# Residual adds of the scan stage moved from VectorE to TensorE and ScalarE

## The chip, the cores and the metric

The kernel runs on one core of one Trainium2 chip. The metric is the device time of one execution in microseconds (us), the median of several runs. A trace of one execution shows what each engine did: TensorE (PE; its weight loads are shown apart as PEld), VectorE (DVE), ScalarE (ACT), GpSimd (POOL), and SyncE (SP), which issues most transfers.

## The reference

Four sequences of 512 tokens with 128 channels in float32 pass through four sublayers with residuals: an RWKV block, an FFN, a Mamba block and the same FFN again. Cut to the last two, which the change touches:

```python
def _mamba(xn, ...):
    xz = xn @ in_proj_w
    xi, z = jnp.split(xz, 2, axis=-1)
    xc = silu(causal_conv(xi) + conv_b)
    dbc = xc @ x_proj_w
    dt = softplus(dbc[..., :DT_RANK] @ dt_proj_w + dt_proj_b)
    Bm, Cm = ...                       # 16 states each
    def step(h, inp):                  # over 512 tokens
        u_t, dt_t, b_t, c_t = inp
        h = exp(dt_t[..., None] * A) * h + (dt_t * u_t)[..., None] * b_t[:, None, :]
        return h, einsum('bds,bs->bd', h, c_t)
    ...
    y = (ys + xc * D_skip) * silu(z)
    return y @ out_proj_w

def _ffn(x):
    h = silu(x @ wg.T) * (x @ wu.T)    # 384 hidden
    return h @ wd.T

x = xn + _mamba(xn_affine)             # inside the block, and x is added once more outside
x = x + _ffn(_layernorm(x))
```

## The kernel before

The 2048 tokens are B = 4 batches q of T = 512 tokens. The residual stream of a batch is the tile `X[q]`, 128 partitions by 512, four blocks of 128 tokens with tokens on the partitions. Each engine has its own program, an order written out by hand, and the programs meet in semaphores. Up to about 155 us they work through the first sublayers of all batches. Then comes the scan stage: a loop over n = 16 g + s, where g is the batch (4) and s the state (16). All five engines run this loop in their own code.

For one n, the steps are these. ScalarE (`unit`, L875) writes two exponentials, the decay, into a pair of PSUM banks. TensorE (`spread`, L528, L523 in g = 0) copies the row of B over the partitions into PSUM. VectorE (`drive`, L1184) multiplies it with `DU`; for every fourth state GpSimd does this in two halves (`drive_apart`, L1408). VectorE (`scan`, L1196) runs the recurrence over 1024 columns. GpSimd (`weigh`, L1393) multiplies the states with the row of C. TensorE (`total`, L554) adds the result to the sum `bank_y` by an identity product, three steps later. The rings hold four drives and states, two decays and six terms, so each engine can be a few steps ahead of the next.

Around the loop body hang the pieces of the previous batches. In batch g, for q = g - 1: at s = 2 VectorE gates the sum (`gate_y`, L1205); at s = 4 and 6 TensorE makes two blocks each of the Mamba output (`mamba_output`, L396) in the bank `bank_f`; at s = 7 VectorE adds the stream (`add_mamba`, L1210) and takes the statistics of the norm (`stats_of`, L973, L977); at s = 7 GpSimd makes the root and the shift (`last_root`, L1317 to L1376); at s = 11 and 12 ScalarE normalises (`last_norm`, L905); at s = 13 TensorE turns the result and begins the FFN's gate products (L501). Before that, at s = 4 to 7, ScalarE prepares the stream of the current batch (`residual`, L894), which sets `x_plain`. For q = g - 2: at s = 8 to 10 TensorE makes the up products (`up`, L506), one state later VectorE the hidden products (`hidden_part`, L1149); at s = 11 TensorE makes the down projection (`down`, through the helper `back`, L322) in the same bank `bank_f`, and at s = 12 VectorE adds it to the stream (`add_ffn`, L1153), which SyncE then stores.

An engine's queue is in order. TensorE's code for one n is: spread of the next state, total of state n - 3, then the pieces above. VectorE's is: drive of n, scan of n - 1, then its pieces. The last batch (q = 3) has code of its own after the loop, and so has the down projection of q = 2.

Of the kernel before, what the change touches and what calls it, by code (L numbers as in the profile page):

```python
# [22 lines left out]
ALU = mybir.AluOpType  # L23
ACT = mybir.ActivationFunctionType
# [4 lines left out]
P = 128  # L29
B, T, C = 4, 512, 128  # L30
NB = T // P
# [3 lines left out]
HJ = HID // P  # L35
DI = 256
DH = DI // P
RANK, NS, TAPS = 8, 16, 4
RING = 4
APART = RING - 1  # L40
LAG = 3
# [15 lines left out]
def last_ffn(q, j, m=0):  # L57

    return HJ * (q + m) + j + 1
# [17 lines left out]
def build(nc, x_in, vec_in, att_in, fkw_in, frw_in, fvw_in, ffn_in, inp_in, xpj_in, dtw_in, outp_in,  # L77
          ident_in, sel_in, out):
    with ExitStack() as ctx:
        def sb(name, shape, dt=F32):  # L80
            return ctx.enter_context(nc.sbuf_tensor(name, shape, dt))

        def sem(name):
            return ctx.enter_context(nc.semaphore(name))
# [7 lines left out]
        ffn = sb("ffn", [P, 3, HID])  # L92
# [14 lines left out]
        ident, minus = eye[:, :], minus_eye[:, :]  # L107
# [10 lines left out]
        X = [sb(f"X{q}", [P, T]) for q in QS]  # L118
# [10 lines left out]
        def tile(q, i):  # L129
            return SCR[:, 8 * q + i, :]  # L130
# [13 lines left out]
        def hidden_tile(i, q, j):  # L144

            if i == 1 and q == B - 1:
                return SCR[:, (2 * RING + 4, 2 * RING + 5, 4 * RING)[j], :]
            return SCR[:, 4 + j, :] if i == 1 else tile(q, 4 + j)
# [19 lines left out]
        bank_o = [bank_f] * (B - 1)  # L168
# [4 lines left out]
        down_bank = first_bank  # L173
# [19 lines left out]
        x_chan, x_ffn, x_mamba, x_last = (sem(n) for n in ("x_chan", "x_ffn", "x_mamba", "x_last"))  # L193
        shift_set, shift_set4, plain_made, x_plain = (
            sem(n) for n in ("shift_set", "shift_set4", "plain_made", "x_plain"))
# [17 lines left out]
        hn_made, gate_out, gate_kept, gate_silu, up_out, hidden, down_out = (  # L213
            sem(n) for n in ("hn_made", "gate_out", "gate_kept", "gate_silu", "up_out", "hidden", "down_out"))
# [11 lines left out]
        y_gated, o_out = sem("y_gated"), sem("o_out")  # L226
# [6 lines left out]
        def blocks(t):  # L233

            return t.rearrange("p (n c) -> p n c", c=P)
# [65 lines left out]
        def _(pe):  # L301
            mm = nc.tensor.matmul
# [15 lines left out]
            def back(dst, weights, srcs):  # L318

                for n in range(NB):  # L320
                    for j, (w, src) in enumerate(zip(weights, srcs)):
                        last = mm(blocks(dst)[:, n, :], blocks(src)[:, n, :], w, start=(j == 0),  # L322
                                  stop=(j == len(srcs) - 1), skip_group_check=True)
                return last
# [66 lines left out]

            def mamba_output(q, n):

                pe.wait_ge(y_gated, q + 1)
                for h in range(DH):
                    last = mm(blocks(bank_o[q])[:, n, :], blocks(XC[q][:, h, :])[:, n, :], outp[:, h, :],  # L396
                              start=(h == 0), stop=(h == DH - 1), skip_group_check=True)
                last.then_inc(o_out, 1)

            def first_gate(q, j):  # L400
# [106 lines left out]

            def down(q):
                pe.wait_ge(hidden, last_ffn(q, HJ - 1))
                back(down_bank[1][q], [ffn[:, 2, j * P:(j + 1) * P] for j in range(HJ)],  # L510
                     [hidden_tile(1, q, j) for j in range(HJ)]).then_inc(down_out, 1)

            def drive_number(n):

# [46 lines left out]
            for n in range(NS * B):  # L561
                g, s = divmod(n, NS)
# [25 lines left out]
                if g >= 2 and s == 2 * RING + HJ:  # L588
                    down(g - 2)
# [65 lines left out]
        def _(act):  # L655
            activation = nc.scalar.activation
# [210 lines left out]
            def unit(n):  # L867

                g, s = divmod(n, NS)
                if n >= 2:  # L870
                    act.wait_ge(scanned, n - 1)
                else:
                    act.wait_ge(zeros_set, n + 1)
                for h in range(DH):
                    last = activation(decay_ring[n % 2][:, h, 1:T], DT[g][:, h, 1:T], ACT.Exp,  # L875
                                      scale=nega[:, NS * h + s:NS * h + s + 1])
                last.then_inc(decayed, 1)

            def first_part(q):
                act.wait_ge(rows_taken, q + 1)  # L880
                activation(ST[q], U[q][:], ACT.Copy).then_inc(stack1, 1)
# [9 lines left out]
            def residual(q, n):  # L891
                if n == 0:
                    act.wait_ge(normed[4], q + 1)
                last = activation(blocks(X[q])[:, n, :], blocks(X[q])[:, n, :], ACT.Identity,  # L894
                                  bias=shift[q][:, n:n + 1], scale=factor[q][:, n:n + 1])
                if n == NB - 1:
                    last.then_inc(x_plain, 1)

            def last_norm(q, n):

                if n == 0:
                    act.wait_ge(last_shift, q + 1)
                    act.wait_ge(dt_out, B)
                    act.wait_ge(bc_stored[q], 16)
                last = activation(blocks(U[q])[:, n, :], blocks(X[q])[:, n, :], ACT.Identity,  # L905
                                  bias=shift[q][:, n:n + 1], scale=rstd[q][:, 0, n:n + 1])
                if n == NB - 1:
                    last.then_inc(normed[5], 1)
# [3 lines left out]
            for n in range(NS * B):  # L912
                g, s = divmod(n, NS)
                unit(n)
                for q in QS[1:]:
                    step = s - SPLIT_FROM - 2 * (q - 1)
                    if g == 0 and step == 0:
                        first_part(q)
                    if g == 0 and step == 2:
                        second_part(q)  # L920
                    if g == 0 and step == 3:
                        third_part(q)
                if RING <= s < 2 * RING:
                    residual(g, s - RING)
                if g >= 1 and s in (NS - 5, NS - 4):
                    for k in range(2):
                        last_norm(g - 1, 2 * (s - NS + 5) + k)
                if g >= 1 and s == NS - 2:
                    normed5(g - 1)
                if g >= 1 and s == NS - 1:  # L930
                    keep_last_gate(g - 1, 0)
                if g >= 2 and s < 2:
                    keep_last_gate(g - 2, s + 1)
                if g >= 2 and s == 2:
                    last_gates(g - 2)
# [14 lines left out]
        def _(dve):  # L950
            ve = nc.vector
            ve.memset(power[:], -0.5).then_inc(power_set, 1)
            for q in QS:
                ve.memset(H[q][:, 0:1], 0.0)
                ve.memset(PP[q][:, 0:1], -1e38)
                last = ve.memset(XI[q][:, :, 0:3], 0.0)
# [36 lines left out]
            XS, US = [X[q][:, :] for q in QS], [U[q][:, :] for q in QS]  # L993
# [157 lines left out]
            def add_ffn(q):  # L1151
                dve.wait_ge(down_out, q + 1)
                ve.tensor_tensor(XS[q], down_bank[1][q], XS[q], ALU.add).then_inc(x_last, 1)  # L1153
# [50 lines left out]
                    dve.wait_ge(du_first, 1)  # L1204
                ve.tensor_tensor(XC[g][:], bank_y[:], SZ[g][:], ALU.mult).then_inc(y_gated, 1)  # L1205

            def add_mamba(g):
                dve.wait_ge(o_out, NB * (g + 1))
                dve.wait_ge(x_plain, g + 1)
                ve.tensor_tensor(XS[g], bank_o[g], XS[g], ALU.add).then_inc(x_mamba, 1)  # L1210
                dve.wait_ge(x_mamba, g + 1)
                stats_of(5, XS, g)

# [9 lines left out]
            for n in range(NS * B):  # L1223
                g, s = divmod(n, NS)
                if g >= 1 and s == 0:
                    dve.wait_ge(du_made, g)
                if n % RING != APART and n > 2:
                    drive(n)
                if n >= 1:
                    scan(n - 1)  # L1230
                if 0 < n <= 2:
                    drive(n)
                if g >= 1 and s == LAG - 1:
                    gate_y(g - 1)
                if g >= 1 and s == LAG + 4:
                    add_mamba(g - 1)
                if g >= 2 and 2 * RING < s <= 2 * RING + HJ:
                    hidden_part(g - 2, s - 2 * RING - 1)
                if g >= 2 and s == 2 * RING + HJ + 1:
                    add_ffn(g - 2)  # L1240
            scan(NS * B - 1)

            def last_weigh():
# [65 lines left out]
        def _(pool):  # L1309
# [105 lines left out]
            for n in range(NS * B):  # L1415
                g, s = divmod(n, NS)
                if n < NS * B - 1:
                    weigh(n)
                if n % RING == APART and n + 1 < NS * B:
                    drive_apart(n // RING + 1, 0)  # L1420
                if n % RING == 0 and n >= 1:
                    drive_apart(n // RING, 1)
                if g < B - 1 and s in (NS - 7, NS - 6):
                    drive_input(g + 1, s - NS + 7)
                if g >= 1 and s == RING * 2 - 1:
                    last_root(g - 1)
            for m in range(2):
                n = slice(m * (NB // 2), (m + 1) * (NB // 2))
# [59 lines left out]
```

## Time and profile before

| | |
|---|---|
| median of 3 runs | 396.46 us (396.40 to 396.47) |
| profiled execution, its time | 398.07 us |
| profiled execution, its span | 396.3 us |
| TensorE busy | 341.3 us, 86% |
| VectorE busy | 333.3 us, 84% |
| GpSimd busy | 251.3 us, 63% |
| ScalarE busy | 222.6 us, 56% |
| mean granted clock of TensorE | 0.97 |

The span runs from the first to the last instruction that the trace shows; the profiled execution's time is somewhat longer than the span. Busy shares are means over all stages: the first 155 us and the scan stage have different limits, so the scan stage has to be read by itself.

### The profile page before, as it was taken

Reading aid. Unit: us, or ns where it says so; the run is one execution under the profiler, and the core shown is the slowest. Engines: PE = TensorE matmul, PEld = TensorE weight load, DVE = VectorE, ACT = ScalarE, POOL = GpSimd, SP = SyncE. Lnnn points to the kernel's source line nnn. Section 1 sums busy time; section 2 is a strip of 40 time slices with the busy share of each in tenths; the row PEclk is TensorE's granted clock in tenths of the full one; section 3 lists DMA queues with packets and bytes.
Section 4 is the critical chain, followed back from the end, with each engine's and each line's share of the span. In section 5 each row is a group of like instructions: output and inputs, shape, how many; then the busy total and the mean of one; then the engine's idle time right before and its main releaser. Section 6 shows DMA issues by size and latency. Waiting matters only on the chain.

```text
span 396.3 us, 3912 instructions
## 1 busy us (share of the span) xinstructions
PE 341.3 (86%) x1180; PEld 173.3 (44%) x1180; DVE 333.3 (84%) x506; ACT 222.6 (56%) x347; POOL 251.3 (63%) x181
## 2 busy tenths in 40 slices
PE   0799999999999997599987867688869878789987
PEld 0343667767566432133332422233425324325366
DVE  5797897574577963959999999989999999999672
ACT  2599888753324887437543444558535576344511
POOL 4543463340324002659999998999979999799510
PEclk9999999999999996579999998999999999999999
DMA  8300000000000005212224431433332344313001
GB/s 259 110 0 1 2 0 2 2 2 0 0 2 0 0 21 167 76 56 99 93 72 130 111 106 53 106 106 107 114 99 81 87 128 127 110 53 106 0 2 53
DMA packets 17574, 26.17 MB, mean 66 GB/s; under 512 B 1801, under 2 KB 6418, under 8 KB 17554
## 3 DMA queue, kind: packets, MB, share of 16 engines
q1 hardware_dynamic: 16210, 24.79, 21.3%
q10 hardware_dynamic: 1344, 1.14, 0.9%
q8 instruction: 9, 0.15, 0.2%
q14 instruction: 11, 0.09, 0.1%
HBM read 24.61 MB, written 1.31 MB: 65 GB/s over the span
## 4 chain that ended last, share of the span: by engine, by line
PE 43%; DVE 23%; POOL 13%; issue 11%; ACT 8%; DMA 1%; POOLq 0%; DVEq 0%; ACTq 0%
DVE SCR L1196 13%; PE PS L315 8%; PE PS L322 8%; POOL SCR L1393 5%; DVE SCR L1184 5%; ACT PS L875 4%; POOL XI L1393 3%; POOL SCR L1408 3%; PE PS L406 3%; PE PS L411 3%; PE PS L554 3%; PE PS L369 2%; PE PS L370 2%; PE PS L309 2%; DVE stats L973 1%
## 5 line engine op out<-in xcount | busy, mean ns | idle before, releaser
L1196 DVE TENSOR_TENSOR_SCAN SCR<-PS,SCR 128x1024 f32<-128x1024 f32 x64 | 145.1, 2281 | 3.7 <-ACT PS L875 2.4
L875 ACT ACTIVATE PS<-DT,nega 128x511 f32<-128x511 f32 x128 | 83.0, 680 | 87.8 <-DVE SCR L1196 87.5
L1393 POOL TENSOR_TENSOR SCR<-SCR,PP 128x1024 f32<-128x1024 f32 x43 | 101.3, 2363 | 12.6 <-DVE SCR L1196 12.6
L554 PE MATMUL PS<-SCR,eye 128*128 128x512 f32 x176 | 86.8, 618 | 7.3 <-POOL SCR L1393 7.2
L1184 DVE TENSOR_TENSOR SCR<-DU,PS 128x1024 f32<-128x1024 f32 x48 | 57.6, 1200 | 6.4 <-PE PS L523 4.9
L1408 POOL TENSOR_TENSOR SCR<-DU,XI 128x512 f32<-128x512 f32 x32 | 40.8, 1277 | 27.1 <-DMA XI<-bc_rows 27.1
L554 PEld LDWEIGHTS PS<-SCR,eye 128*128 128x128 f32 x176 | 32.9, 195 | 44.6 <-issue 30.0
L1393 POOL TENSOR_TENSOR XI<-SCR,PP 128x1024 f32<-128x1024 f32 x20 | 47.3, 2371 | 6.5 <-DVE SCR L1196 6.5
L554 PE MATMUL PS<-XI,eye 128*128 128x512 f32 x80 | 38.1, 599 | 1.2 <-POOL XI L1393 1.2
L1317 POOL TENSOR_SCALAR rstd<-moments 128x4 f32<-128x4 f32 x19 | 4.6, 243 | 43.7 <-DVE moments L977 43.0
L528 PE MATMUL PS<-H,sel 128*128 128x512 bf16 x36 | 14.1, 393 | 16.4 <-DVE SCR L1184 15.9
L1323 POOL TENSOR_TENSOR rstd<-rstd,power 128x4 f32<-128x4 f32 (+1 forms) x19 | 24.8, 1304 | 1.6
L523 PE MATMUL PS<-U,eye 16*128 16x512 f32 x24 | 16.4, 767 | 6.6 <-DVE SCR L1184 6.6
L554 PEld LDWEIGHTS PS<-XI,eye 128*128 128x128 f32 x80 | 15.0, 194 | 16.0 <-issue 12.7
L322 PEld LDWEIGHTS PS<-ffn,SCR 128*128 128x128 f32 x168 | 19.5, 192 | 3.0 <-DVE SCR L1149 1.4
L322 PE MATMUL PS<-ffn,SCR 128*128 128x128 f32 x168 | 19.9, 276 | 0.0
L528 PEld LDWEIGHTS PS<-H,sel 128*128 128x128 bf16 x36 | 3.5, 96 | 37.5 <-DVE SCR L1184 37.0
L309 PE MATMUL PS<-eye,SCR 128*128 128x128 f32 x64 | 10.3, 290 | 9.2 <-DVE SCR L989 9.2
L989 DVE TENSOR_SCALAR SCR<-X,moments,rstd 128x128 f32<-128x128 f32 x48 | 15.6, 388 | 2.5 <-POOL rstd L1323 2.5
L1134 DVE SCALAR_TENSOR_TENSOR XC<-XI,vec,XC 128x512 f32<-128x512 f32 x24 | 16.7, 749 | 0.3
L973 DVE BATCH_NORM_STATS2 stats<-X 128x6 f32<-128x128 f32 x60 | 13.0, 280 | 3.3 <-DMA X<-in_x_dram 3.1
L322 PEld LDWEIGHTS PS<-fvw,SCR 128*128 128x128 f32 x128 | 14.8, 192 | 1.0 <-issue 1.0
(175 smaller groups left out, 581.3 us busy)
## 6 DMA issues: line engine op xcount, KB each, us to landing
PP<-bc_rows SPq DMA_DIRECT2D x64, 256.0 KB, 3.1
XI<-bc_rows SPq DMA_DIRECT2D x16, 256.0 KB, 3.3
out_dram<-X SPq DMA_DIRECT2D x3, 256.0 KB, 3.6
ffn_int<-in_ffn_dram ACTq DMA_DIRECT2D x1, 576.0 KB, 8.8
X<-in_x_dram SPq DMA_DIRECT2D x2, 256.0 KB, 3.6
X<-in_x_dram ACTq DMA_DIRECT2D x2, 256.0 KB, 6.1
sel<-in_sel_dram SPq DMA_DIRECT2D x1, 512.0 KB
att<-in_att_dram SPq DMA_DIRECT2D x1, 256.0 KB, 6.6
```

The costliest lines, as they stand in the source:

```text
L309: last = nc.tensor.transpose(blocks(first_bank[k == 5][q])[:, n, :], blocks(src)[:, n, :], ident)
L315: last = mm(dst, w, src, start=(start and j == 0), stop=(j == len(terms) - 1), skip_group_check=True)
L322: last = mm(blocks(dst)[:, n, :], blocks(src)[:, n, :], w, start=(j == 0), stop=(j == len(srcs) - 1), skip_group_check=True)
L528: mm(bank_b, sel[:, s, :], ST[g], start=True, stop=True).then_inc(b_spread, 1)
L554: last = mm(bank_y[:, h, :], ident, term_ring[n % TERMS][:, h, :], start=False, stop=(n % NS == NS - 1), skip_group_check=True)
L875: last = activation(decay_ring[n % 2][:, h, 1:T], DT[g][:, h, 1:T], ACT.Exp, scale=nega[:, NS * h + s:NS * h + s + 1])
L973: last = ve.bn_stats(stats[q][:, n, :], blocks(src[q])[:, n, :])
L1184: ve.tensor_tensor(drive_ring[r], DU[n // NS][:], bank_b.unsqueeze(1).to_broadcast([P, DH, T]), ALU.mult).then_inc(driven, 1)
L1196: ve.tensor_tensor_scan(flat(state_ring[r]), flat(decay_ring[r % 2]), flat(drive_ring[r]), 0.0, ALU.mult, ALU.add).then_inc(scanned, 1)
L1323: gp.tensor_tensor(rstd[q][:, 0:m, :], rstd[q][:, 0:m, :], power[:, 0:m, :], ALU.pow).then_inc(rstd_made[k], 1)
L1393: gp.tensor_tensor(term_ring[n % TERMS], state_ring[r], c_ring[r].unsqueeze(1).to_broadcast([P, DH, T]), ALU.mult).then_inc(weighed, 1)
L1408: made = gp.tensor_tensor(drive_ring[APART][:, h, :], DU[g][:, h, :], b_ring[i % 2], ALU.mult)
```

## The change

In batches q = 0, 1, 2 the product that starts the sum of the Mamba output is now an identity product of the stream `X[q]`, block by block, so that the bank holds stream plus output; ScalarE copies the bank into `X[q]` (`take_mamba`) at s = 7. VectorE no longer adds; its statistics move from s = 7 to s = 8, behind the next scan, and GpSimd's root moves from s = 7 to s = 8. For q = 0 and 1 the down projection begins with identity products too, and ScalarE copies the result (`take_last`) at s = 12, where VectorE added. The code for q = 3 and the last part of q = 2 keep their adds.

```diff
             def mamba_output(q, n):
+                pe.wait_ge(x_plain, q + 1)
+                mm(blocks(bank_o[q])[:, n, :], ident, blocks(X[q])[:, n, :], start=True, stop=False, skip_group_check=True)
                 pe.wait_ge(y_gated, q + 1)
                 for h in range(DH):
                     last = mm(blocks(bank_o[q])[:, n, :], blocks(XC[q][:, h, :])[:, n, :], outp[:, h, :],
-                              start=(h == 0), stop=(h == DH - 1), skip_group_check=True)
+                              start=False, stop=(h == DH - 1), skip_group_check=True)
...
             def down(q):
                 pe.wait_ge(hidden, last_ffn(q, HJ - 1))
-                back(down_bank[1][q], [ffn[:, 2, j * P:(j + 1) * P] for j in range(HJ)],
-                     [hidden_tile(1, q, j) for j in range(HJ)]).then_inc(down_out, 1)
+                for n in range(NB):
+                    if q < B - 2:
+                        mm(blocks(down_bank[1][q])[:, n, :], ident, blocks(X[q])[:, n, :], start=True, stop=False,
+                           skip_group_check=True)
+                    for j in range(HJ):
+                        last = mm(blocks(down_bank[1][q])[:, n, :], blocks(hidden_tile(1, q, j))[:, n, :],
+                                  ffn[:, 2, j * P:(j + 1) * P], start=(j == 0 and q == B - 2), stop=(j == HJ - 1),
+                                  skip_group_check=True)
+                last.then_inc(down_out, 1)
...
+            def take_mamba(q):
+                act.wait_ge(o_out, NB * (q + 1))
+                activation(X[q][:], bank_o[q], ACT.Copy).then_inc(x_mamba, 1)
+
+            def take_last(q):
+                act.wait_ge(down_out, q + 1)
+                activation(X[q][:], down_bank[1][q], ACT.Copy).then_inc(x_last, 1)
...
+                if g >= 1 and s == LAG + 4:
+                    take_mamba(g - 1)
+                if g >= 2 and s == 2 * RING + HJ + 1:
+                    take_last(g - 2)
...
-            def add_mamba(g):
-                dve.wait_ge(o_out, NB * (g + 1))
-                dve.wait_ge(x_plain, g + 1)
-                ve.tensor_tensor(XS[g], bank_o[g], XS[g], ALU.add).then_inc(x_mamba, 1)
+            def mamba_stats(g):
                 dve.wait_ge(x_mamba, g + 1)
                 stats_of(5, XS, g)
...
-                if g >= 1 and s == LAG + 4:
-                    add_mamba(g - 1)
+                if g >= 1 and s == LAG + 5:
+                    mamba_stats(g - 1)
...
-                if g >= 2 and s == 2 * RING + HJ + 1:
-                    add_ffn(g - 2)
...
-                if g >= 1 and s == RING * 2 - 1:
+                if g >= 1 and s == RING * 2:
                     last_root(g - 1)
```

On VectorE, around the Mamba statistics of q = 0 in batch g = 1, the rows before are these; `SCR<-DU,PS` is a drive, `SCR<-PS,SCR 128x1024` a scan, and `X<-PS,X` the add.

```order
L1184 TENSOR_TENSOR SCR<-DU,PS 128x1024
L1196 SCALAR_TENSOR_TENSOR SCR<-PS,SCR 128x1024 x2
L1210 TENSOR_TENSOR X<-PS,X 128x512
L973 BN_STATS stats<-X 128x6 x4
L977 BN_AGGR moments<-stats 128x2 x4
L1184 TENSOR_TENSOR SCR<-DU,PS 128x1024
L1196 SCALAR_TENSOR_TENSOR SCR<-PS,SCR 128x1024
```

At the same place the changed kernel has these.

```order
L1205 TENSOR_TENSOR SCR<-DU,PS 128x1024
L1217 SCALAR_TENSOR_TENSOR SCR<-PS,SCR 128x1024 x2
L1205 TENSOR_TENSOR SCR<-DU,PS 128x1024
L1217 SCALAR_TENSOR_TENSOR SCR<-PS,SCR 128x1024
L994 BN_STATS stats<-X 128x6 x4
L998 BN_AGGR moments<-stats 128x2 x4
L1205 TENSOR_TENSOR SCR<-DU,PS 128x1024
```

The add is gone, and the statistics stand one drive and one scan later.

On TensorE, around the down projection of q = 0 in batch g = 2, the rows before are these; `H,sel` is a spread, `eye 128x512 x2` a total, `SCR,ffn 128x512` an up product, and `ffn,SCR 128x128` the projection.

```order
L506 MATMUL PS<-SCR,ffn 128x512
L554 MATMUL PS<-XI,eye 128x512 x2
L322 MATMUL PS<-ffn,SCR 128x128 x12
L528 MATMUL PS<-H,sel 128x512
L554 MATMUL PS<-XI,eye 128x512 x2
```

In the changed kernel the same place has these; `X,eye` is an identity product of the stream.

```order
L508 MATMUL PS<-SCR,ffn 128x512
L563 MATMUL PS<-XI,eye 128x512 x2
L514 MATMUL PS<-X,eye 128x128
L517 MATMUL PS<-ffn,SCR 128x128 x3
L514 MATMUL PS<-X,eye 128x128
L517 MATMUL PS<-ffn,SCR 128x128 x3
L514 MATMUL PS<-X,eye 128x128
L517 MATMUL PS<-ffn,SCR 128x128 x3
L514 MATMUL PS<-X,eye 128x128
L517 MATMUL PS<-ffn,SCR 128x128 x3
L537 MATMUL PS<-H,sel 128x512
L563 MATMUL PS<-XI,eye 128x512 x2
```

Four products of 128x128 are added between the total and the next spread.

## Rows read from the trace of the kernel before

**Rows 1.** The page: busy us, share, instructions of each engine; chain shares by engine.

```profile
PE 341.3 (86%) x1180; PEld 173.3 (44%) x1180; DVE 333.3 (84%) x506; ACT 222.6 (56%) x347; POOL 251.3 (63%) x181
...
PE 43%; DVE 23%; POOL 13%; issue 11%; ACT 8%; DMA 1%; POOLq 0%; DVEq 0%; ACTq 0%
```

**Rows 2.** Waits from 190 to 370 us: waiter <- releaser: total us, times, longest.

```profile
DVE SCR L1196 <- POOL SCR L1408: 1.2, 1, 1.2
...
POOL SCR L1393 <- DVE SCR L1196: 5.7, 6, 2.3
```

**Rows 3.** Timeline in g = 1: start, duration, instruction [idle before <- releaser].

```profile
233.79 0.67 DVE L1210 TENSOR_TENSOR X<-PS,X 128x512 f32<-128x512 f32 x1
...
234.49 0.87 DVE L973 BATCH_NORM_STATS2 stats<-X 128x6 f32<-128x128 f32 x4
...
235.69 1.19 DVE L1184 TENSOR_TENSOR SCR<-DU,PS 128x1024 f32<-128x1024 f32 x1
236.80 2.28 DVE L1196 TENSOR_TENSOR_SCAN SCR<-PS,SCR 128x1024 f32<-128x1024 f32 x1
...
239.16 2.35 POOL L1393 TENSOR_TENSOR XI<-SCR,PP 128x1024 f32<-128x1024 f32 x1 [2.25 <-DVE SCR L1196]
...
244.53 2.34 POOL L1393 TENSOR_TENSOR SCR<-SCR,PP 128x1024 f32<-128x1024 f32 x1
...
248.06 2.36 POOL L1393 TENSOR_TENSOR SCR<-SCR,PP 128x1024 f32<-128x1024 f32 x1
```

**Rows 4.** Timeline of TensorE in the attention output, identity products.

```profile
45.34 0.39 PE L361 MATMUL PS<-U,eye 128*128 128x128 f32 x2
...
45.79 0.39 PE L361 MATMUL PS<-U,eye 128*128 128x128 f32 x2
```

**Rows 5.** Timeline of TensorE in g = 1 around the Mamba output.

```profile
231.49 1.05 PE L396 MATMUL PS<-outp,XC 128*128 128x128 f32 x8
...
236.93 0.39 PE L528 MATMUL PS<-H,sel 128*128 128x512 bf16 x1 [2.67 <-DVE SCR L1184]
...
237.16 3.31 PE L554 MATMUL PS<-SCR,eye 128*128 128x512 f32 x4
```

**Rows 6.** Groups by line, 195 to 370 us: busy us, mean ns | idle before.

```profile
L860 ACT ACTIVATE SCR<-PS 128x512 f32<-128x512 f32 x7 | 4.1, 591 | 5.5 <-PE PS L501 5.5
```

**Rows 7.** Timeline of ScalarE at s = 7 (g = 1) and s = 13 (g = 2).

```profile
232.96 0.48 ACT L894 ACTIVATE X<-X,shift,factor 128x128 f32<-128x128 f32 x1
...
306.09 1.30 ACT L875 ACTIVATE PS<-DT,nega 128x511 f32<-128x511 f32 x2 [1.80 <-DVE SCR L1196]
```

**Rows 8.** Timeline of VectorE at the end of g = 1.

```profile
262.32 2.29 DVE L1196 TENSOR_TENSOR_SCAN SCR<-PS,SCR 128x1024 f32<-128x1024 f32 x1 [1.21 <-POOL SCR L1408]
```

**Rows 9.** Timeline in g = 2 around the down projection (L322).

```profile
302.06 0.67 DVE L1149 TENSOR_TENSOR SCR<-PS,SCR 128x512 f32<-128x512 f32 x1
...
302.78 2.94 PE L322 MATMUL PS<-ffn,SCR 128*128 128x128 f32 x24
...
305.57 0.38 PE L528 MATMUL PS<-H,sel 128*128 128x512 bf16 x1
...
305.97 0.67 DVE L1153 TENSOR_TENSOR X<-PS,X 128x512 f32<-128x512 f32 x1
...
306.56 1.21 DVE L1184 TENSOR_TENSOR SCR<-DU,PS 128x1024 f32<-128x1024 f32 x1
...
311.00 4.47 DVE L1196 TENSOR_TENSOR_SCAN SCR<-PS,SCR 128x1024 f32<-128x1024 f32 x2
```

**Rows 10.** Timeline of GpSimd and VectorE at the loop's end.

```profile
364.05 2.37 POOL L1393 TENSOR_TENSOR SCR<-SCR,PP 128x1024 f32<-128x1024 f32 x1 [0.32 <-DVE SCR L1196]
...
372.47 1.22 DVE L1248 TENSOR_TENSOR SCR<-SCR,PP 128x1024 f32<-128x1024 f32 x1 [0.82 <-POOL SCR L1393]
```

**Rows 11.** Stretches: length, busy us of PE, PEld, DVE, ACT, POOL; clock, DMA share, GB/s.

```profile
235.00:240.00 5.00, 3.07 (x5) 1.07 (x5) 4.96 (x9) 1.09 (x3) 2.75 (x2) 0.75 0.31 105
...
303.00:308.00 5.00, 4.84 (x30) 3.50 (x30) 5.00 (x5) 2.59 (x5) 5.00 (x4) 1.00 0.33 94
```

## The prediction

> **What bounds the kernel now.** I read the page's busy shares and its chain first. They name no single engine: TensorE is busy 86% and holds 43% of the chain, VectorE 84% and 23%, GpSimd 63% and 13%, ScalarE 56% and 8% [rows 1]. The change lies in the scan stage (from 158 to 372 us), so I went to the waits of that stage, which say who is late: between 190 and 370 us VectorE waited 1.2 us for GpSimd, once, and next to nothing else, while GpSimd waited 5.7 us in its largest entry, six times, for VectorE's scans [rows 2]. The reader should see two engines of nearly equal load, VectorE slightly longer, each waiting for the other at one place per batch. A microsecond off VectorE therefore counts in full only where GpSimd can follow, and nothing of a new wait on VectorE's queue is hidden.
>
> I number the 64 steps n = 16g + s (g the batch whose states are scanned, s the state); the additions stand in g = 1, 2, 3. g = 1 runs from about 208 us, g = 2 from 260, g = 3 from 315 to 372.
>
> **The Mamba part (g = 1, 2, 3).** Before, VectorE's add starts at 233.79 and the statistics at 234.49, so the add holds its queue 0.70 us; statistics end and the next drive starts at 235.69 [rows 3]. The add goes, the statistics move behind the next scan. VectorE's queue gets 0.70 us shorter in each of the three batches: -2.1 us.
>
> What pays for it: four identity products on TensorE and one copy on ScalarE per batch. Price of a product: in the attention output the same form (identity against a 128x128 block, alternating with a second product) starts a pair every 0.45 us, 45.34 to 45.79, so 0.22 each [rows 4]. Two more per half of the Mamba output are 0.45 us. The second half starts at 231.49 and would end near 233.0 instead of 232.5; TensorE's next order from VectorE came at 236.93 [rows 5], or 235.1 when the drive moves up, so this hides. The copy costs about 0.59 us, as ScalarE's other 128x512 copies out of PSUM do [rows 6]. It stands after the exponential and residual of s = 7, which end at 233.4 [rows 7], so it ends near 234.0. Its consumers are the statistics, now behind the scan at 237, and TensorE's first up product behind it. If that cover went, the statistics would wait, 1 us per us. I take zero.
>
> [...]
>
> Does GpSimd follow? At this place it waited 2.25 us for scan 23 [rows 3]. Now scan 23 follows scan 22 directly, 1.90 us earlier (236.80 less 1.90 is 234.90), ends 2.28 later at 237.18, and GpSimd, free at 236.9, waits 0.4. Scan 24 starts 0.70 earlier, at 239.41, ends at 241.69, so weigh 24 starts at 241.77. The root block of the norm, which stood ahead of weigh 24, now stands behind it: weigh 23 to weigh 24 was 5.37 us and weigh 24 to weigh 25 was 3.53, so the root block is 1.84. Weigh 25 starts at 241.77 + 3.53 + 1.84 = 247.14 instead of 248.06: GpSimd gains 0.92, a bit more than VectorE. From there GpSimd does not pause until the one place where VectorE waits for it, 1.21 us at 262.32 [rows 8]. VectorE is there 0.70 early, GpSimd 0.92, the wait shrinks by 0.22. So **g = 1 gives -0.92 us**, g = 2 and g = 3 give -0.70 each, with GpSimd 0.2 per batch ahead of its need.
>
> The norm's shift on GpSimd now comes near 247.1 instead of 244.5; ScalarE's normalisation at s = 11 may wait for it by some tenths, with exponentials behind it that no scan needs for over 2 us. Zero.
>
> **The FFN part (g = 2 and 3, one each).** Removing the add frees the slot from 305.97 to 306.56, 0.59 us [rows 9]. But the eight records of four identity products go into the down projection, and that stands at a place where TensorE has no slack. The projection may start only when the third hidden product (302.06, 0.67 long) is done: it starts at 302.78. Behind it in TensorE's queue stands the spread of the next state, which starts at 305.57 and takes 0.38, to 305.95. VectorE's next drive needs that spread; it did not notice, because the add covered until 306.56 [rows 9]. Now the projection is 4 x 0.223 = 0.89 us longer, the spread starts at 306.46 and ends at 306.84, and VectorE, ready at 305.97, waits until 306.88 (0.04 for the signal, near the 0.05 from the hidden product's end to 302.78). So VectorE loses 0.32 us against before, where it was to gain 0.59: **+0.32 us in each of g = 2 and 3**. Bounds of the product's price: 0 (then -0.59 each), and 0.45 at the lower clock (rival 3).
>
> ScalarE takes the result near 306.6 + 0.6 = 307.2, then two normalisations of 0.43 that stood before, then the exponential of s = 13, which ran at 306.09 after a wait of 1.80 us [rows 7]: now 308.1 to 309.4. The scan that reads it starts at 311.00 [rows 9] and is shifted by less than the margin of 1.6. Zero, but one microsecond per microsecond if ScalarE comes 1.6 later. SyncE's store and TensorE's turn of the next norm need the stream later still.
>
> **The end.** VectorE's last weighing waits 0.82 us for GpSimd at 372.47. GpSimd's run up to there begins with a wait of 0.32 for a scan at 364.05 [rows 10], so it follows VectorE. Nothing after 372 us changes: the last batch's own adds and the projection of batch 2 stay as they were.
>
> **Sum:** -0.92 - 0.70 - 0.70 + 2 x 0.32 = -1.68 us on the profiled execution's span of 396.30 (its time was 398.07; the median of the three runs shown is 396.46, close to the span). 396.46 - 1.68 gives **394.8 us**, 0.4% faster.
>
> **Rivals.**
> 1. TensorE hides its products (they overlap weight loads better than in the attention output, or the spread is not what VectorE waits for): the FFN adds are gained in full, -0.92 - 1.40 - 1.18 = -3.5, 393.0 us. Against it: the projection already starts 0.05 after its release. 0.09.
> 2. GpSimd sets the pace: the chain runs over GpSimd in stretches of g = 1 and its work does not shrink. If VectorE's gains of g = 2 and 3 turn into waits for GpSimd, -0.92 + 0.64 = -0.3 remains, 396.2 us, no change. For it: nearly equal loads. Against it: VectorE never waited for GpSimd in g = 2 and 3 before the end. 0.11.
> 3. Slower: TensorE runs at its lower clock in the down projections. The granted clock averaged 0.75 from 235 to 240 us [rows 11] after TensorE had waited 2.67 us, and four records of a total then took 3.31 us [rows 5]; part of that stretch ran at the 1.2 GHz level. At it a record of the projection takes 0.22 us instead of 0.11, so 32 take 7.1 us instead of 3.6, and VectorE waits some 3.9 us more than before per batch. One such batch makes -2.0 + 3.9 = +1.9, 398.4 us; it decides from the point where one projection is 1.7 us longer than reckoned. Where the projection stands, from 303 to 308 us, the clock was 1.00 [rows 11], so 0.05. By the Trainium skill, TensorE: Matmul & The Clock Gate, Part 1, idleness throttles and sustained work releases; the fall in g = 1 fits it, and the product is extra work, which by it speaks against this rival.
> 4. Slower: ScalarE, blocked on the projection with the exponentials queued behind, is later than the 1.6 us of margin; two batches that are 3 us late each would cost 2.8 against 1.7, 397.6 us. 0.03.
>
> My forecast has 0.72, its own range 394.2 to 395.4 (0.1 to 0.3 us of error in each of five places). The range from **394.1 to 396.2** takes in rival 2 and leaves out 1, 3 and 4, 0.17. No change means within 0.2% (0.8 us), about what a measurement of this kernel can tell: faster 0.79 (forecast nearly whole, and rival 1), same 0.13, slower 0.08.
>
> **What would show it.** VectorE: a wait for TensorE's spread of about 0.9 us at s = 13 of g = 2 and 3, none at the statistics; its wait for GpSimd in g = 1 down from 1.21 to about 1.0. GpSimd: the wait of 2.25 in each batch split into about 0.4 and 1.0. ScalarE: a wait of about 3.3 us for the projection and no exponential that a scan waits for. The stretches from gate to gate shorten by 0.9, then 0.4. I am wrong if the wait at s = 13 is missing (rival 1), if waits of VectorE for GpSimd grow (2), if the clock falls there (3).

## The result, and the profile after

The changed kernel takes 394.83 us (median of 5 runs, 394.68 to 395.73) against 396.47 of the kernel before: the medians differ by 1.64 us. The ratio of times over all runs is 0.9949, 95% interval 0.9931 to 0.9966, which is 1.3 to 2.7 us less. The forecast was 394.8. The profiled execution has a span of 393.6 us (its time 395.38), 2.7 below the one of before; not all of that is the change, as the next paragraphs show.

The page's busy shares and its chain by engine answer to [rows 1].

```profile
PE 341.5 (87%) x1220; PEld 177.0 (45%) x1220; DVE 330.0 (84%) x501; ACT 224.9 (57%) x352; POOL 251.6 (64%) x181
...
PE 46%; DVE 21%; POOL 12%; issue 10%; ACT 9%; DMA 1%; POOLq 0%; DVEq 0%; ACTq 0%
```

VectorE has 5 instructions and 3.3 us less; TensorE has 40 records more (20 products), ScalarE 5 copies more. Which of this counts is seen only in the stage.

To measure the stage I use four landmarks of VectorE: the gates of the sums (one at s = 2 of each of g = 1, 2, 3) and its last weighing after the loop. Between them lie three stretches. The timeline of VectorE in the changed kernel (start, duration, instruction, idle before) shows the landmarks and each of its waits in between.

```profile
217.40 1.23 DVE L1226 TENSOR_TENSOR XC<-PS,SZ 128x1024 f32<-128x1024 f32 x1
...
260.45 2.29 DVE L1217 TENSOR_TENSOR_SCAN SCR<-PS,SCR 128x1024 f32<-128x1024 f32 x1 [1.00 <-POOL SCR L1424]
...
269.52 1.23 DVE L1226 TENSOR_TENSOR XC<-PS,SZ 128x1024 f32<-128x1024 f32 x1 [0.16 <-PE PS L563]
...
304.27 1.22 DVE L1205 TENSOR_TENSOR SCR<-DU,PS 128x1024 f32<-128x1024 f32 x1 [0.82 <-PE PS L537]
...
323.12 1.22 DVE L1226 TENSOR_TENSOR XC<-PS,SZ 128x1024 f32<-128x1024 f32 x1
...
357.87 1.22 DVE L1205 TENSOR_TENSOR SCR<-DU,PS 128x1024 f32<-128x1024 f32 x1 [0.82 <-PE PS L537]
...
369.80 1.23 DVE L1264 TENSOR_TENSOR SCR<-SCR,PP 128x1024 f32<-128x1024 f32 x1 [0.84 <-POOL SCR L1409]
```

The same landmarks of the kernel before are these (the last weighing stands in [rows 10], at 372.47).

```profile
218.33 1.22 DVE L1205 TENSOR_TENSOR XC<-PS,SZ 128x1024 f32<-128x1024 f32 x1
...
271.40 1.22 DVE L1205 TENSOR_TENSOR XC<-PS,SZ 128x1024 f32<-128x1024 f32 x1 [0.16 <-PE PS L554]
...
325.40 1.23 DVE L1205 TENSOR_TENSOR XC<-PS,SZ 128x1024 f32<-128x1024 f32 x1
```

Subtracted, the three stretches were 53.07, 54.00 and 47.07 us, and are 52.12, 53.60 and 46.68: shorter by 0.95, 0.40 and 0.39, together 1.74. The first gate stands 0.93 earlier, but no instruction ahead of it in the scan stage differs. Among the profiles of this study the first gate lies anywhere from 217.17 to 219.07, so this is variation of the part before the stage, and it blurs single times by a microsecond or two. Between these two profiles it arose nearly whole, 0.84 of 0.93, from 122 to 154 us, where the granted clock differed (0.90 before and 0.93 after, from 120 to 160 us). The stretches between the landmarks do not show it; they are what the experiments below are read by, beside the ratios. Each kernel's stretches come from one profile; where kernels have the same code in a stretch, they agree within 0.03 us.

The place where GpSimd waited for VectorE [rows 3] looks like this after the change, in the timelines of VectorE and GpSimd.

```profile
236.17 0.84 DVE L994 BATCH_NORM_STATS2 stats<-X 128x6 f32<-128x128 f32 x4
...
237.34 1.19 DVE L1205 TENSOR_TENSOR SCR<-DU,PS 128x1024 f32<-128x1024 f32 x1
...
236.32 2.35 POOL L1409 TENSOR_TENSOR XI<-SCR,PP 128x1024 f32<-128x1024 f32 x1 [0.32 <-DVE SCR L1217]
...
240.81 2.36 POOL L1409 TENSOR_TENSOR SCR<-SCR,PP 128x1024 f32<-128x1024 f32 x1 [0.91 <-DVE SCR L1217]
```

GpSimd's one wait of 2.25 us became two of 0.32 and 0.91, and VectorE's statistics follow a scan without a gap. The copy of the Mamba sum is no burden for ScalarE, which after it goes on at once.

```profile
232.03 0.48 ACT L903 ACTIVATE X<-X,shift,factor 128x128 f32<-128x128 f32 x1
232.53 0.60 ACT L910 ACTIVATE X<-PS 128x512 f32<-128x512 f32 x1
233.02 1.29 ACT L884 ACTIVATE PS<-DT,nega 128x511 f32<-128x511 f32 x2
```

And the projection, to compare with [rows 9]: the first and last identity products, the spread behind them, ScalarE's copy, and the exponential and the scan of s = 13.

```profile
300.18 0.49 PE L514 MATMUL PS<-X,eye 128*128 128x128 f32 x2
...
302.96 0.39 PE L514 MATMUL PS<-X,eye 128*128 128x128 f32 x2
303.18 0.83 PE L517 MATMUL PS<-ffn,SCR 128*128 128x128 f32 x6
303.85 0.38 PE L537 MATMUL PS<-H,sel 128*128 128x512 bf16 x1
...
304.05 0.60 ACT L914 ACTIVATE X<-PS 128x512 f32<-128x512 f32 x1 [3.18 <-PE PS L517]
...
305.31 1.29 ACT L884 ACTIVATE PS<-DT,nega 128x511 f32<-128x511 f32 x2
...
308.72 4.46 DVE L1217 TENSOR_TENSOR_SCAN SCR<-PS,SCR 128x1024 f32<-128x1024 f32 x2
```

From the projection's start to the spread's start it is 303.85 - 300.18 = 3.67 us, against 2.79 before, 0.88 more. The spread ends at 304.23 and VectorE starts at 304.27, after a wait of 0.82.

### The profile page after: what moved, and what is told of

Its sections match the earlier page's. It is cut to its first block, busy times and chain, and to the rows that moved or that the text cites. A ratio compares the mean times of both kernels' runs of the same rounds, so it can differ in the third digit from the quotient of the medians.

```text
span 393.6 us, 3989 instructions
## 1 busy us (share of the span) xinstructions
PE 341.5 (87%) x1220; PEld 177.0 (45%) x1220; DVE 330.0 (84%) x501; ACT 224.9 (57%) x352; POOL 251.6 (64%) x181
## 4 chain that ended last, share of the span: by engine, by line
PE 46%; DVE 21%; POOL 12%; issue 10%; ACT 9%; DMA 1%; POOLq 0%; DVEq 0%; ACTq 0%
DVE SCR L1217 13%; PE PS L315 8%; PE PS L322 7%; POOL SCR L1409 5%; ACT PS L884 5%; DVE SCR L1205 4%; PE PS L563 3%; PE PS L408 3%; POOL XI L1409 3%; PE PS L413 3%; POOL SCR L1424 3%; PE PS L517 2%; PE PS L369 2%; PE PS L370 2%; PE PS L309 2%
## 5 line engine op out<-in xcount | busy, mean ns | idle before, releaser
L563 PE MATMUL PS<-SCR,eye 128*128 128x512 f32 x176 | 85.1, 607 | 5.3 <-POOL SCR L1409 5.2
L322 PEld LDWEIGHTS PS<-fvw,SCR 128*128 128x128 f32 x128 | 14.8, 192 | 1.0 <-issue 1.0
L322 PE MATMUL PS<-fvw,SCR 128*128 128x128 f32 x128 | 14.9, 275 | 0.0
L315 PE MATMUL PS<-H,att 128*128 128x512 f32 x24 | 13.4, 640 | 1.6 <-ACT H L708 1.6
```

Source lines behind the costliest of these rows:

```text
L315: last = mm(dst, w, src, start=(start and j == 0), stop=(j == len(terms) - 1), skip_group_check=True)
L563: last = mm(bank_y[:, h, :], ident, term_ring[n % TERMS][:, h, :], start=False, stop=(n % NS == NS - 1), skip_group_check=True)
```

## The experiments

My theory was that VectorE's queue sets the stage: the Mamba part shortens it, and the FFN part lengthens it because TensorE's added products delay a spread that VectorE needs. Against it stood rival 1 (TensorE hides its products, so both parts gain), rival 2 (GpSimd sets the pace), rival 3 (the clock falls at the projections) and rival 4 (work on ScalarE delays scans). The table sums up the runs, in microseconds, by the stretches between the landmarks in each run's profile, and by the ratio of times to the kernel before. The intervals of the change, of Mamba alone and of the split projection overlap: that these three differ is read from the stretches.

| kernel | g = 1 | g = 2 | g = 3 to the end | sum | against before | ratio of times, 95% |
|---|---|---|---|---|---|---|
| before | 53.07 | 54.00 | 47.07 | 154.14 | | |
| the change | 52.12 | 53.60 | 46.68 | 152.40 | -1.74 | 0.9949 (0.9931 to 0.9966) |
| Mamba alone | 52.12 | 53.26 | 46.34 | 151.72 | -2.42 | 0.9933 (0.9913 to 0.9953) |
| FFN alone | 53.07 | 54.32 | 47.40 | 154.79 | +0.65 | 1.0020 (1.0003 to 1.0036) |
| projection split | 52.14 | 52.68 | 45.97 | 150.79 | -3.35 | 0.9925 (0.9903 to 0.9948) |
| FFN products twice | 52.13 | 54.49 | 47.55 | 154.17 | +0.03 | 1.0004 (0.9988 to 1.0020) |
| Mamba products twice | 52.12 | 53.61 | 46.65 | 152.38 | -1.76 | 0.9959 (0.9944 to 0.9973) |
| shift alone | 52.72 | 53.88 | 46.94 | 153.54 | -0.60 | 0.9984 (0.9970 to 0.9997) |
| no shift | 52.68 | 53.80 | 46.86 | 153.34 | -0.80 | 0.9981 (0.9967 to 0.9995) |
| 2 spare copies | 52.14 | 53.60 | 46.67 | 152.41 | -1.73 | one run |
| 6 spare copies | 52.14 | 55.55 | 48.39 | 156.08 | +1.94 | one run |

**Mamba alone.** From the changed kernel, the FFN part taken back.

```diff
-                for n in range(NB):
-                    if q < B - 2:
-                        mm(blocks(down_bank[1][q])[:, n, :], ident, blocks(X[q])[:, n, :], start=True, stop=False,
...
-                last.then_inc(down_out, 1)
+                back(down_bank[1][q], [ffn[:, 2, j * P:(j + 1) * P] for j in range(HJ)],
+                     [hidden_tile(1, q, j) for j in range(HJ)]).then_inc(down_out, 1)
...
-                if g >= 2 and s == 2 * RING + HJ + 1:
-                    take_last(g - 2)
...
+                if g >= 2 and s == 2 * RING + HJ + 1:
+                    add_ffn(g - 2)
```

> Only the Mamba part of the change; the FFN add is back on VectorE. My theory (the FFN part costs 0.32 us in each of two batches, the Mamba part gives 0.92 + 0.70 + 0.70): 2.3 us faster than before, 394.1, thus 0.6 to 0.7 below the full change, and no wait of VectorE for a spread at s = 13. Rival 1 (the FFN part gains too): only 2.3 faster where the full change would be faster still; this run would be slower than the full change by 1.2. Rival 2 (GpSimd sets the pace): as the full change, within 0.2.

The stage is 2.42 us shorter than before and 0.68 shorter than with the full change; the median was 394.64, against 396.79 of the kernel before, run beside it. VectorE has no wait for a spread. So the FFN part costs, and rival 1 is out; against before, g = 2 and 3 shrink by 0.74 and 0.73, which rival 2 does not allow. The two gates that bound g = 2 are these.

```profile
269.29 1.22 DVE L1217 TENSOR_TENSOR XC<-PS,SZ 128x1024 f32<-128x1024 f32 x1 [0.16 <-PE PS L556]
...
322.55 1.23 DVE L1217 TENSOR_TENSOR XC<-PS,SZ 128x1024 f32<-128x1024 f32 x1
```

**FFN alone.** From the kernel before, with the changed `down`, `take_last`, and no `add_ffn`; the Mamba part as before.

> Only the FFN part of the change on the kernel before. My theory: 0.6 to 0.7 us slower than before, 397.1, with a wait of VectorE of 0.8 to 0.9 us for the spread at s = 13 of g = 2 and 3, because the projection is 0.89 us longer and the removed add gives back only 0.59. Rival 1: 1.2 us faster. Rival 2: no change.

Measured: g = 1 is untouched (53.07), g = 2 and 3 are longer by 0.32 and 0.33; the interval of the ratio, 1.0003 to 1.0036, just leaves out no change. The timeline of TensorE and VectorE at the place shows the step itself.

```profile
302.82 0.49 PE L512 MATMUL PS<-X,eye 128*128 128x128 f32 x2
...
306.50 0.38 PE L535 MATMUL PS<-H,sel 128*128 128x512 bf16 x1
...
306.91 1.22 DVE L1197 TENSOR_TENSOR SCR<-DU,PS 128x1024 f32<-128x1024 f32 x1 [0.82 <-PE PS L535]
```

The projection starts at 302.82 against 302.78 before, the spread at 306.50 against 305.57, the drive at 306.91 against 306.56 [rows 9]. The projection started 0.04 later, the drive 0.35: taking an add off VectorE has made VectorE's next step later.

**The projection split.** The full change with the same products in another order.

```diff
                 if g >= 2 and s == 2 * RING + HJ:
-                    down(g - 2)
+                    down(g - 2, range(0, 2))
+                if g >= 2 and s == 2 * RING + HJ + 1:
+                    down(g - 2, range(2, NB))
...
-                if g >= 2 and s == 2 * RING + HJ + 1:
+                if g >= 2 and s == 2 * RING + HJ + 2:
                     take_last(g - 2)
```

> The full change with the down projection cut in two: two blocks at s = 11, two at s = 12 behind the next spread and total, ScalarE's copy at s = 13. The work is the same. My theory: the spread of s = 13 is no longer late, VectorE's wait there is gone and the 0.59 us per batch come in, so 3.3 to 3.5 us faster than before, about 393.1, 1.6 to 1.8 below the full change. Rival 2 (GpSimd sets the pace): the wait only moves to GpSimd's products and the time stays within 0.4 of the full change. A rival of the FFN part (the copy on ScalarE is what is late, not the projection): no better than the full change, since the copy comes later here.

The stage is 3.35 us shorter than before, and 1.61 shorter than with the full change; the median was 393.84, against 396.79 of the kernel before. The timelines show the place, and VectorE's last weighing at the end.

```profile
301.64 0.83 PE L517 MATMUL PS<-ffn,SCR 128*128 128x128 f32 x6
302.31 0.38 PE L538 MATMUL PS<-H,sel 128*128 128x512 bf16 x1
302.52 1.88 PE L564 MATMUL PS<-XI,eye 128*128 128x512 f32 x4
304.24 0.38 PE L514 MATMUL PS<-X,eye 128*128 128x128 f32 x2
...
303.61 1.19 DVE L1208 TENSOR_TENSOR SCR<-DU,PS 128x1024 f32<-128x1024 f32 x1
...
306.23 0.60 ACT L917 ACTIVATE X<-PS 128x512 f32<-128x512 f32 x1 [1.20 <-PE PS L517]
...
368.41 1.23 DVE L1267 TENSOR_TENSOR SCR<-SCR,PP 128x1024 f32<-128x1024 f32 x1 [1.06 <-POOL SCR L1412]
```

The spread now stands between two blocks and the others and ends at 302.69, 0.92 before VectorE asks for it at 303.61; there is no wait. The same amount of added products, at another place, costs nothing here. ScalarE's copy, which the edit moves one state on, is two microseconds later behind the projection's start than in the full change and hurts nothing. GpSimd took part of the gain only at the very end: from 356.45 us on it no longer pauses, and VectorE's last weighing waits 1.06 us for it instead of 0.84. So against Mamba alone the split FFN part gives 0.58 in g = 2, but only 0.37 in g = 3. Of all kernels run this has the shortest stage.

**FFN products twice.** The identity product of each block in the projection is issued a second time, starting the sum anew.

```diff
-                    if q < B - 2:
+                    for again in range(2 * (q < B - 2)):
                         mm(blocks(down_bank[1][q])[:, n, :], ident, blocks(X[q])[:, n, :], start=True, stop=False,
```

> The full change with the four identity products of the down projection issued twice (the second starts the sum anew, so the result is the same). My theory: each extra 0.89 us of TensorE is paid in full by VectorE's wait, which grows from 0.82 to 1.7 in each of two batches: 1.8 us slower than the full change, 0.0 to 0.2 slower than before. Rival 1 or a wait that is hidden: no change to the full change.

The wait grows from 0.82 to 1.71 in both batches, by 0.89 each; the stage is 1.77 longer than with the full change, as long as before.

```profile
306.84 1.22 DVE L1205 TENSOR_TENSOR SCR<-DU,PS 128x1024 f32<-128x1024 f32 x1 [1.71 <-PE PS L537]
...
361.32 1.22 DVE L1205 TENSOR_TENSOR SCR<-DU,PS 128x1024 f32<-128x1024 f32 x1 [1.71 <-PE PS L537]
```

**Mamba products twice.** The same doubling ahead of the Mamba output.

```diff
                 mm(blocks(bank_o[q])[:, n, :], ident, blocks(X[q])[:, n, :], start=True, stop=False, skip_group_check=True)
+                mm(blocks(bank_o[q])[:, n, :], ident, blocks(X[q])[:, n, :], start=True, stop=False, skip_group_check=True)
```

> The full change with each identity product ahead of the Mamba output issued twice (same result). My theory: these products lie in TensorE's slack, another 0.45 us per half costs nothing, so within 0.2 us of the full change. A rival (every added product on TensorE costs, wherever it stands): 3 x 0.89 = 2.7 us slower than the full change.

The stage is 152.38 against 152.40: twelve more products, about 2.7 us of TensorE's time at 0.22 each, and nothing in the stage. The same product costs all of itself at one place and nothing at the other.

**Shift alone.** The kernel before with statistics and root one state later; VectorE keeps its adds.

```diff
                 ve.tensor_tensor(XS[g], bank_o[g], XS[g], ALU.add).then_inc(x_mamba, 1)
+
+            def mamba_stats(g):
                 dve.wait_ge(x_mamba, g + 1)
                 stats_of(5, XS, g)
...
                 if g >= 1 and s == LAG + 4:
                     add_mamba(g - 1)
+                if g >= 1 and s == LAG + 5:
+                    mamba_stats(g - 1)
...
-                if g >= 1 and s == RING * 2 - 1:
+                if g >= 1 and s == RING * 2:
                     last_root(g - 1)
```

> The kernel before with only the shift: VectorE keeps the add at s = 7, its statistics move to s = 8 behind the next scan and GpSimd's root moves to s = 8. My theory: VectorE's queue is as long as before, only GpSimd gets its scan earlier, so the one wait of 1.21 us in g = 1 shrinks by about 0.2: 0.2 us faster than before, 396.2; GpSimd's wait of 2.25 splits into about 1.1 and 1.0. Rival 2 (GpSimd sets the pace): most of the Mamba part's gain comes from here, 1 us or more faster.

It gave 0.35 us in g = 1 and 0.12, 0.13 in the other two: 0.60, where I expected 0.2. Of it 0.2 is the shorter wait for GpSimd in g = 1 (1.00 after 1.21), as reckoned. The other 0.12 per batch I had not seen; VectorE's timeline shows it.

```profile
233.32 0.67 DVE L1210 TENSOR_TENSOR X<-PS,X 128x512 f32<-128x512 f32 x1
233.91 1.21 DVE L1184 TENSOR_TENSOR SCR<-DU,PS 128x1024 f32<-128x1024 f32 x1
...
237.24 0.85 DVE L973 BATCH_NORM_STATS2 stats<-X 128x6 f32<-128x128 f32 x4
...
238.41 1.19 DVE L1184 TENSOR_TENSOR SCR<-DU,PS 128x1024 f32<-128x1024 f32 x1
```

Here an independent drive follows the add 0.59 us after its start. Before, the statistics, which read the add's result, followed after 0.70 [rows 3]. Statistics and the drive behind them are 1.17 apart instead of 1.20. Together 0.14 us that the shift saves, before any add is removed.

**No shift.** The full change with statistics and root at s = 7.

```diff
-                if g >= 1 and s == LAG + 5:
+                if g >= 1 and s == LAG + 4:
                     mamba_stats(g - 1)
...
-                if g >= 1 and s == RING * 2:
+                if g >= 1 and s == RING * 2 - 1:
                     last_root(g - 1)
```

> The full change without the shift: statistics and GpSimd's root stay at s = 7. My theory: VectorE's statistics now follow ScalarE's copy, which ends about when the scan of s = 6 does, so VectorE waits some 0.2 us or less per batch and the wait for GpSimd in g = 1 stays at 1.2: 0.8 to 1.4 us faster than before, that is 0.2 to 0.9 slower than the full change. Rival 2: all of the full change's gain is gone, within 0.3 of before.

The stage is 0.80 shorter than before, 0.94 longer than with the full change. The statistics wait for ScalarE's copy in every batch. In g = 1 the view shows it; in g = 2 it lists no wait, but the statistics start 4.55 us after the pair of scans, 0.17 later than an instruction that nothing holds back (4.38, from 228.47 to 232.85 in the changed kernel), and so they do in g = 3.

```profile
233.28 0.87 DVE L994 BATCH_NORM_STATS2 stats<-X 128x6 f32<-128x128 f32 x4 [0.23 <-ACT X L910]
...
281.26 4.46 DVE L1217 TENSOR_TENSOR_SCAN SCR<-PS,SCR 128x1024 f32<-128x1024 f32 x2
285.81 0.88 DVE L994 BATCH_NORM_STATS2 stats<-X 128x6 f32<-128x128 f32 x4
```

The wait for GpSimd in g = 1 stays at 1.21. So more than half of the change's net gain hangs on the shift: with the add moved to ScalarE, the one state of distance is what keeps ScalarE's copy off VectorE's queue.

**Spare copies on ScalarE.** Behind `take_last`, two or six copies of a constant 128x512 tile into a tile that nothing reads. The edit is shown for two; for six, the 2 of the range and the 2 of the wait are a 6.

```diff
+        spare, spare_made = sb("spare", [P, T]), sem("spare_made")
...
                 act.wait_ge(down_out, q + 1)
                 activation(X[q][:], down_bank[1][q], ACT.Copy).then_inc(x_last, 1)
+                act.wait_ge(loaded_s, 16 * SMALL)
+                for again in range(2):
+                    activation(spare[:], inp[:], ACT.Copy).then_inc(spare_made, 1)
+                    act.wait_ge(spare_made, 2 * q + again + 1)
```

> The full change with two spare copies of a 128x512 constant on ScalarE right behind its copy of the FFN sum (into a tile that nothing reads). My theory: ScalarE's exponential for s = 13 had ended at 306.60 and its scan began at 308.72, a margin of 2.1 us; two copies take about 1.3, so no scan waits for ScalarE and the scan stage is as long as with the full change, within 0.1 us. A rival (work on ScalarE at this place delays the scans): 2.6 us longer.

> The full change with six spare copies there, about 3.8 us. My theory: 2.1 us of it are margin and the rest is paid, VectorE's scan of s = 13 waits some 1.7 us for the exponential in each of g = 2 and 3, the scan stage 3 to 4 us longer than with the full change. If the margin is wider than thought: less.

Two copies (1.28 us) left the stage at 152.41. Six took 3.93 and made it 3.68 longer than with the full change; the timeline shows the exponentials and the scan that waits.

```profile
304.61 3.93 ACT L918 ACTIVATE spare<-inp 128x512 f32<-128x512 f32 x6
308.57 0.88 ACT L927 ACTIVATE U<-X,shift,rstd 128x128 f32<-128x128 f32 x2
309.36 2.50 ACT L885 ACTIVATE PS<-DT,nega 128x511 f32<-128x511 f32 x4
...
310.72 4.47 DVE L1222 TENSOR_TENSOR_SCAN SCR<-PS,SCR 128x1024 f32<-128x1024 f32 x2 [1.86 <-issue]
```

The view puts the wait of 1.86 down to "issue", but the first exponential of L885 (x4 are two states) ends near 310.6, half-way through its row, and the scan follows. The margin of ScalarE at this place is real and about 2.1 us wide (3.93 of copies less 1.86 of wait); rival 4 exists, but only beyond it.

## Why the prediction was right

**The Mamba part.** Forecast -0.92, -0.70, -0.70; Mamba alone measured -0.95, -0.74, -0.73. The size was right, its reading partly not: I put the whole 0.70 down to the add. Shift alone shows that 0.12 to 0.14 of the gain is the later start of the statistics behind the add, so the add itself is some 0.6. Nearly all of this lay inside the step as priced, since both went together.

**GpSimd follows.** Forecast: its wait of 2.25 splits into 0.4 and 1.0, the wait of VectorE goes from 1.21 to about 1.0. Measured 0.32, 0.91 and 1.00. The sentence that each of the two engines waits for the other at one place per batch was too wide: VectorE waited for GpSimd in g = 1 alone, and the sum used it so. The four products of the Mamba output and the copy on ScalarE were put at zero: with the products doubled the stage did not move.

**The FFN part.** Forecast +0.32 in each of two batches; FFN alone measured +0.32 and +0.33. The price of a product, 0.22 us from the attention output, was confirmed twice: 0.88 for four in the change, 0.89 more for four more. The wait of about 0.9 us reads 0.82 in the view, which counts from the listed end of the scan (2.28 us after its start), while an instruction that waits for nothing starts 2.20 after it. The exponential behind the copy was forecast to have 1.6 us of margin; it has 2.1. Of the difference 0.32 is the scan itself, which the same wait moved back and which I had left at its old place; the rest is that each instruction of ScalarE starts about 0.1 before the listed end of the one ahead of it (copy at 304.05, normalisations at 304.55, exponentials at 305.31), where I had added full lengths.

**The end.** VectorE's last weighing waited 0.84 us, against 0.82, and the stretch behind it did not change: from the last weighing to the end of the span it is 23.8 us both times.

**The rivals.** Rival 1 fell with FFN alone, rival 2 with Mamba alone and the split projection, up to the 0.2 us that GpSimd took at the end of the latter. Rival 3 did not come up: VectorE's waits behind the projection were 0.82 in both batches, the 32 records took the price of the higher level (2.4 GHz), and the granted clock was 1.00 from 300 to 310 and from 350 to 365 us. By the Trainium skill, TensorE: Matmul & The Clock Gate, Part 1, activity releases the throttle of TensorE; where the added products of the projection stand the clock was at its higher level before and after, so no run here tests it. At another place a fall did come and cost nothing: in g = 1 Mamba alone has the same instructions as the full change, its granted clock was 0.72 from 240 to 245 us and 0.70 from 250 to 255, against 1.00 and 1.00, and the stretch was 52.12 us in both. Of rival 4 the spare copies give the point from which it would have decided.

The Trainium skill, ScalarE: Activation LUTs, Rules for kernel authors, wants `add` on VectorE and not on ScalarE. The change puts no add on ScalarE: TensorE adds inside its sum and ScalarE only copies, so no run here tests that rule. What the runs show is that the Mamba part gains 0.7 us per batch although ScalarE's copy (0.60 us) is hardly shorter than the add that it replaces (0.67), because VectorE's queue sets the stage there and ScalarE's does not.

The sum of the stage was -1.68 forecast and -1.74 measured, and that the mechanism was right rests on the stretches. That the medians differ by 1.64, within 0.04 of the forecast, is luck: the interval of the ratio allows 1.3 to 2.7. Of the 2.7 us between the profiled spans the change made 1.74; the other 0.9 lies ahead of the first gate.

## What to carry to other kernels

Price an instruction by its place in the queue, not by its length: before work is moved onto an engine, look at what stands behind the place in that queue, and at which cover (here the very add that was removed) had hidden it. The same product cost 0.22 us of 0.22 behind a late release and nothing where the next order came later. When such a move costs, cut the work and let the waited-for instruction through between the parts: the same products, split around one spread, turned a loss of 0.3 us per batch into a gain of 0.58 in g = 2 and 0.37 in g = 3, where GpSimd's own run to the end took the rest.

## What the runs showed of the hardware

An instruction of VectorE that reads the result of the one ahead of it starts later than an independent one: 0.70 against 0.59 us after the start of the same 128x512 add. It is not that statistics start later as such: behind a scan they start 2.20 us after the scan's start (233.97 to 236.17 in the changed kernel), and so does a drive (238.44 to 240.64). I had not expected that a plain reordering gains by this.

The part ahead of the scan stage varies between executions by up to 1.9 us at its end (first gate from 217.17 to 219.07) with the same instructions, while the stretches of the scan stage repeat within 0.03 us between kernels that are alike there. It varies at three places. The same step of VectorE's statistics near 56 us starts anywhere from 55.94 to 57.06 us. From the statistics near 122 us to the first drive near 154 us it takes 31.47 to 32.57 us: up to 31.48 in the profiles with a granted clock of 0.93 or 0.94 from 120 to 160 us, 31.92 at 0.92, and 32.24 or more at 0.90 and 0.91. And from the drive near 167 us to the next row of a drive, near 174, it takes 6.24 to 7.63 us. Why it varies there stays open; in the second place it goes with the clock, and no run shows which of the two comes first.
